# Two steps' input products of a GRU as twenty chunk products instead of twenty-one, with chains summed in banks of their own

### What is the reference?

```python
def cell(h, x):                       # x: [128, 512], h: [128, 512], 64 steps, f32
    gi = x @ W_ih + b_ih              # [128, 1536]: reset, update, new
    gh = h @ W_hh + b_hh
    i_r, i_z, i_n = jnp.split(gi, 3, axis=-1)
    h_r, h_z, h_n = jnp.split(gh, 3, axis=-1)
    r = jax.nn.sigmoid(i_r + h_r)
    z = jax.nn.sigmoid(i_z + h_z)
    n = jnp.tanh(i_n + r * h_n)
    return (1.0 - z) * n + z * h
...
x = x + all_states
```

### What does the change do?

The bilinear scheme has 20 products for a pair: 10 in each window. The four products 6, 2, 1 and 5 of the next pair stand in the second window, the others are spread as below. Two chains, `x` (1, 3, 4, 8, 11) and `y` (6, 2, 5, 7, 9), are each summed in a PSUM bank of their own; their partial sums go into several gates, so ACT copies the bank out at certain points (`snapshot`), and DVE adds the copies into the gates' banks. Both reset gates now use one bank, `ps_r`, and DVE adds into it after the state products of r. `a` starts from twice the update gate's bias, and `ps_d` from the bias. The output of an even step is now added after the next step's `reset_and_new`; that of an odd step stays ahead of the next `first_wholes`. The sums of x chunks are formed by POOL: two for the group OPENS, eight for FIRST, four for SECOND. In the first two pairs four products of the third pair are done ahead instead of five, and the setup of the factors makes 15 sums instead of 18. In the last pair the window with no next pair has six products, as before.

```diff
-SLOTS = 21
+SLOTS = 20
...
             def first_window(p, k, waits=False):
-                pe.wait_ge(chain_begun, p - 1)
-                pe.wait_ge(l_lo_ready[1], p - 1)
-                product(ps_r1, 16, waits=waits).then_inc(p16_done, 1)
-                product(ps_r0, 12, waits=waits)
-                product(ps_r0, 15, waits=waits)
-                pe.wait_ge(in_begun, 2 * p - 3)
-                product(ps_in, 11, waits=waits)
-                product(ps_in, 17, last=True, waits=waits)
-                pe.wait_ge(chain_16_kept, p - 1)
-                product(ps_r1, 1, waits=waits).then_inc(p1_done, 1)
-                pe.wait_ge(seed_z1_ready, p - 1)
-                product(ps_z1[k], 4, waits=waits)
-                product(ps_z1[k], 13, waits=waits)
-                product(ps_z0, 14, first=True, waits=waits)
-                product(ps_z0, 20, waits=waits).then_inc(first_inputs_done, 1)
-            def open_next(p, waits=False):
-                pe.wait_ge(l_lo_ready[0], p - 1)
-                product(ps_g, 3, first=True, waits=waits).then_inc(p3_done, 1)
-            def begin_next(p, waits=False):
-                pe.wait_ge(seed_r0_ready, p)
-                product(ps_r0, 2, waits=waits)
-                product(ps_r0, 6, waits=waits).then_inc(p26_done, 1)
-            def share_next(p, waits=False):
-                pe.wait_ge(p3_kept, p - 1)
-                product(ps_g, 10, waits=waits)
-                product(ps_g, 21, last=True, waits=waits).then_inc(g_done, 1)
-            def second_window(p, more=True, waits=False):
-                pe.wait_ge(chain_1_kept, p - 1)
-                pe.wait_ge(l_lo_ready[2], p - 1)
-                product(ps_r1, 5, waits=waits)
-                product(ps_r1, 19, waits=waits).then_inc(p519_done, 1)
-                pe.wait_ge(in_begun, 2 * p - 2)
+                x, a, y = ps_x[k], ps_x[1 - k], ps_y[k]
+                pe.wait_ge(x1_kept, p - 1)
+                pe.wait_ge(l_lo_ready[FIRST], p - 1)
+                product(x, 3, waits=waits).then_inc(p3_done, 1)
+                pe.wait_ge(y5_kept, p - 1)
+                product(y, 7, last=True, waits=waits)
+                pe.wait_ge(seed_r_ready, 2 * p - 1)
+                product(ps_r, "b1", waits=waits)
+                pe.wait_ge(x3_kept, p - 1)
+                product(x, 4, waits=waits).then_inc(p4_done, 1)
+                product(ps_r, "b2", waits=waits)
+                pe.wait_ge(seed_d_ready, p - 1)
+                product(ps_d, 10, waits=waits)
+                pe.wait_ge(x4_kept, p - 1)
+                product(x, 8, last=True, waits=waits)
+                pe.wait_ge(seed_in_ready, 2 * p)
+                product(ps_in, "c1", waits=waits)
+                product(ps_in, "c2", last=True, waits=waits)
+                pe.wait_ge(seed_a_ready, p - 1)
+                product(a, "a", waits=waits).then_inc(first_inputs_done, 1)
+            def open_y(p, k, waits=False):
+                pe.wait_ge(l_lo_ready[OPENS], p - 1)
+                product(ps_y[k], 6, first=True, waits=waits).then_inc(p6_done, 1)
+            def go_on_with_y(p, k, waits=False):
+                pe.wait_ge(y6_kept, p - 1)
+                product(ps_y[k], 2, waits=waits).then_inc(p2_done, 1)
+            def open_x(p, k, waits=False):
+                pe.wait_ge(z_ready, 2 * p - 1)
+                product(ps_x[k], 1, first=True, waits=waits)
+            def third_of_y(p, k, waits=False):
+                pe.wait_ge(y2_kept, p - 1)
+                return product(ps_y[k], 5, waits=waits)
+            def second_window(p, k, more=True, waits=False):
+                x, y = ps_x[k], ps_y[k]
                 if more:
-                    open_next(p + 1)
-                    begin_next(p + 1)
-                product(ps_in, 7, waits=waits)
-                product(ps_in, 9, last=True, waits=waits)
+                    open_y(p + 1, 1 - k)
+                pe.wait_ge(l_lo_ready[SECOND], p - 1)
+                product(x, 11, last=True, waits=waits)
+                pe.wait_ge(y7_kept, p - 1)
+                product(y, 9, last=True, waits=waits)
                 if more:
-                    share_next(p + 1)
-                pe.wait_ge(chain_519_kept, p - 1)
-                product(ps_r1, 8, waits=waits)
-                product(ps_r1, 18, waits=waits).then_inc(second_inputs_done, 1)
+                    go_on_with_y(p + 1, 1 - k)
+                    open_x(p + 1, 1 - k)
+                pe.wait_ge(seed_r_ready, 2 * p)
+                product(ps_r, "e1", waits=waits)
+                if more:
+                    third_of_y(p + 1, 1 - k)
+                product(ps_r, "e2", waits=waits)
+                pe.wait_ge(seed_in_ready, 2 * p + 1)
+                product(ps_in, "f1", waits=waits)
+                product(ps_in, "f2", last=True, waits=waits).then_inc(second_inputs_done, 1)
...
+            def snapshot(to, bank_, kept):
+                copy(to, bank_[:, :]).then_inc(kept, 1)
...
+            def keep_x1(p, k, first=False):
...
+                snapshot(x1_copy, ps_x[k], x1_kept)
+            def keep_x3_and_x4(p, k, first=False):
                 act.wait_ge(p3_done, p - 1)
...
+                snapshot(x3_copy, ps_x[k], x3_kept)
+                act.wait_ge(z_ready, 2 * p)
+                seed(ps_d, BIAS_Z, seed_d_ready)
+                seed(ps_in, BIAS_IN, seed_in_ready)
+                act.wait_ge(p4_done, p - 1)
...
+                snapshot(x4_copy, ps_x[k], x4_kept)
...
+            def first_step(p, turn, k, more=True, first=False):
                 t = 2 * p
-                act.wait_ge(p1_done, p - 1)
-                copy(chain_2, ps_r1[:, :]).then_inc(chain_1_kept, 1)
                 act.wait_ge(first_inputs_done, p + 1)
-                round_left(2, p, turn, k)
-                reset_gate(t, ps_r0)
...
+                snapshot(y7_copy, ps_y[k], y7_kept)
+                round_left(SECOND, p, turn, k)
...
+                reset_gate_of_pair(t)
                 if more:
-                    act.wait_ge(r_ready, t + 1)
-                    seed(ps_r0, BIAS_R, seed_r0_ready)
-                    round_left(0, p + 1, turn + k, 1 - k)
+                    round_left(OPENS, p + 1, turn + k, 1 - k)
+                seed_next_reset_gate(t)
...
                 new_gate(t)
-                update_gate(t, ps_z0)
-                act.wait_ge(p519_done, p - 1)
-                copy(chain_1, ps_r1[:, :]).then_inc(chain_519_kept, 1)
+                update_gate(t, ps_x[1 - k])
                 if more:
-                    keep_p3(p + 1)
+                    act.wait_ge(p6_done, p)
...
+                    snapshot(y6_copy[1 - k], ps_y[1 - k], y6_kept)
+                seed(ps_in, BIAS_IN, seed_in_ready)
+                if more:
+                    act.wait_ge(p2_done, p)
+                    snapshot(y2_copy, ps_y[1 - k], y2_kept)
                 new_state(t)
             def second_step(p, turn, k, more=True):
                 t = 2 * p + 1
+                act.wait_ge(second_inputs_done, p + 1)
+                snapshot(x11_copy, ps_x[k], x11_kept)
                 if more:
-                    seed(ps_z1[1 - k], BIAS_Z, seed_z1_ready)
-                    act.wait_ge(second_inputs_done, p + 1)
-                    round_left(1, p + 1, turn + k, 1 - k)
-                reset_gate(t, ps_r1)
+                    snapshot(y5_copy, ps_y[1 - k], y5_kept)
+                    act.wait_ge(x11_kept, p - 1)
+                    seed(ps_x[k], BIAS_Z, seed_a_ready, 2.0)
+                    round_left(FIRST, p + 1, turn + k, 1 - k)
+                reset_gate_of_pair(t)
+                if more:
+                    seed_next_reset_gate(t)
+                    keep_x1(p + 1, 1 - k)
                 new_gate(t)
...
-                update_gate(t, ps_z1[k])
-                keep_chain_16(p + 1)
+                update_gate(t, ps_d)
+                keep_x3_and_x4(p + 1, 1 - k)
                 new_state(t)
...
             def first_wholes(p, k):
-                dve.wait_ge(chain_16_kept, p - 1)
+                t = 2 * p
                 dve.wait_ge(first_inputs_done, p + 1)
-                tt(ps_in[:, :], ps_in[:, :], chain_1, sub).then_inc(in_whole, 1)
-                dve.wait_ge(chain_1_kept, p - 1)
-                tt(chain_2, ps_z1[k][:, :], chain_2, sub).then_inc(z0_part_ready, 1)
-                dve.wait_ge(z0_part_ready, p - 1)
-                tt(ps_z0[:, :], ps_z0[:, :], chain_2, add).then_inc(z0_whole, 1)
-            def second_wholes(p, k):
-                dve.wait_ge(chain_519_kept, p - 1)
+                dve.wait_ge(y7_kept, p - 1)
+                tt(y7_copy, y7_copy, ps_x[k][:, :], sub).then_inc(a_begun, 1)
+                dve.wait_ge(a_begun, p - 1)
+                tt(y7_copy, y7_copy, ps_d[:, :], sub).then_inc(a_part_ready, 1)
+                dve.wait_ge(r_sum_ready, t + 1)
+                dve.wait_ge(x3_kept, p - 1)
```

(255 more changed lines are left out.)

336 lines of the change are left out of this document (143 added, 193 removed).

### What does the profiler show before the change?

The page is one execution under the profiler, slowest core; times in us unless marked ns, Lnnn a source line. Parts: engine busy times, 40 slices in busy tenths (PEclk is TensorE's granted clock), DMA queues, the critical chain, the costliest instruction groups (busy, mean ns, idle before and its releaser), DMA issues. The chain is left out here.

```text
span 1029.7 us, 13794 instructions
## 1 busy us (share of the span) xinstructions
PE 1022.6 (99%) x4375; PEld 820.6 (80%) x4375; DVE 675.6 (66%) x1455; ACT 541.7 (53%) x1235; POOL 281.2 (27%) x463
## 2 busy tenths in 40 slices
PE   9999999999999999999999999999999999999998
PEld 6888888888888888888888888888888888888886
DVE  6898666566575666665765656666656666566675
ACT  7655455554554554555545545545455455455452
POOL 2002322323323323223233233232332332322320
PEclk9999999999999999999999999999999999999999
DMA  9330110110101101101011011011010110110100
GB/s 336 94 102 21 42 42 21 41 32 29 41 20 41 41 20 41 40 21 41 29 32 41 20 41 41 20 41 35 26 41 24 37 41 20 41 41 20 41 32 21
DMA packets 24682, 45.08 MB, mean 44 GB/s; under 512 B 2508, under 2 KB 3020, under 8 KB 24664
## 3 DMA queue, kind: packets, MB, share of 16 engines
q1 hardware_dynamic: 24352, 44.57, 13.0%
q10 hardware_dynamic: 312, 0.29, 0.1%
HBM read 28.07 MB, written 16.78 MB: 44 GB/s over the span
## 5 line engine op out<-in xcount | busy, mean ns | idle before, releaser
L750 POOL TENSOR_TENSOR l_lo<-sums,l_hi 128x256 fp32r<-128x256 f32 (+1 forms) x90 | 91.6, 1018 | 408.6 <-ACT l_hi L535 357.9
L535 ACT ACTIVATE hT<-hT_blocks 32x128 f32<-32x128 f32 x441 | 135.3, 307 | 64.2 <-DVE hT_blocks L836 59.8
L873 DVE TENSOR_TENSOR scratch<-scratch,ps_hn 128x512 f32<-128x512 f32 x64 | 44.0, 688 | 159.5 <-PE ps_hn L327 159.5
L611 ACT ACTIVATE scratch<-scratch 128x512 f32<-128x512 f32 x64 | 40.5, 632 | 179.6 <-DVE scratch L875 179.6
L844 DVE COPY hT<-hT_blocks 32x128 f32<-32x128 f32 x567 | 123.4, 218 | 8.9
L327 PE MATMUL ps_r<-w_hi,l_hi 128*128 128x512 f32 x316 | 125.5, 398 | 1.0 <-ACT w_hi L535 0.9
L327 PE MATMUL ps_r<-w_hi,l_lo 128*128 128x512 f32 x316 | 125.6, 399 | 0.0
L327 PE MATMUL ps_r<-w_lo,l_hi 128*128 128x512 f32 x316 | 125.2, 397 | 0.2 <-DVE w_lo L832 0.2
L327 PE MATMUL ps_r<-wh_hi,hT_hi 128*128 128x512 f32 x256 | 101.3, 396 | 0.1
L327 PE MATMUL ps_r<-wh_hi,hT_lo 128*128 128x512 f32 x256 | 101.3, 396 | 0.0
L327 PE MATMUL ps_hn<-wh_hi,hT_hi 128*128 128x512 f32 x256 | 101.2, 396 | 0.0
(11 more groups left out here) (130 smaller groups left out, 2165.5 us busy)
## 6 DMA issues: line engine op xcount, KB each, us to landing
x_raw<-x_t SPq DMA_DIRECT2D x63, 256.0 KB, 2.6
out_t<-out_both SPq DMA_DIRECT2D x63, 256.0 KB, 2.1
raw<-w_ih SPq DMA_DIRECT2D x11, 512.0 KB, 5.5
raw<-w_hh SPq DMA_DIRECT2D x4, 512.0 KB, 9.6
raw<-w_ih SPq DMA_DIRECT2D x6, 256.0 KB, 4.4
out_both<-w_hh SPq DMA_DIRECT2D x1, 512.0 KB, 9.9
scratch<-w_hh SPq DMA_DIRECT2D x1, 512.0 KB, 10.8
hT<-cond_t SPq DMA_DIRECT2D x1, 256.0 KB, 9.0
```

Source lines behind the costliest of these rows:

```text
L535: return nc.scalar.activation(to, what, ACT.Copy)
L611: nc.scalar.activation(n_gate, n_gate, ACT.Tanh).then_inc(n_ready, 1)
L750: return tt(to, what, hi.bitcast(f32), sub)
L873: tt(n_gate, n_gate, ps_hn[:, :], mult).then_inc(r_ghn_ready, 1)
```

### How long did it take before?

| | before |
|---|---|
| time, median of 3 (lowest, highest) | 1030.38 us (1029.86, 1030.72) |
| the profiled execution: its time, its span | 1031.55 us, 1029.7 us |
| PE busy, instructions | 1022.6 us (99%), 4375 |
| DVE busy, instructions | 675.6 us (66%), 1455 |
| ACT busy, instructions | 541.7 us (53%), 1235 |
| POOL busy, instructions | 281.2 us (27%), 463 |
| all idle time of PE that ended on another engine | 1.2 + 0.9 + 0.2 us, each once |
| mean granted TensorE clock | 0.997 |

### Faster or slower?

Faster: a run takes 1.8% less time than it did.

| | before | changed |
|---|---|---|
| time, median (lowest to highest), 4 runs each | 1030.31 us (1029.86 to 1030.72) | 1010.94 us (1010.55 to 1012.08) |
| ratio, 95% interval | | 0.9815 (0.9803 to 0.9827) |
| span of the profiled execution | 1029.7 us | 1009.0 us |

The account below looks back on a forecast made before the run. TensorE's matmul starts, 0.233 us apart, were taken to set the time. 0.70 - 0.2 - 2 x 0.05 = 0.4 us in 29 pairs, 11.6 us, plus 0.7 ahead, less 1 for setup: 11 us less, 1019 us, between 1010 and 1028.

Parts of the forecast that it names:

- The saving of 21 us: Second windows of 29 pairs and once ahead of them: three matmuls fewer each, 30 x 0.70 = 21 us saved.
- the 9.7 us set against it: Forecast losses: 0.2 us and 2 x 0.05 us of waits in each of 29 pairs, plus 1 us for setup.
- the pace, not the duration: On TensorE, a matmul costs the spacing of starts, 0.233 us, not the 0.40 us shown; three make 0.70 us.
- the times of the new chain: Add into `a` whole at 5.5 us of the first step; block moves 3.5 to 3.6, `hT_lo` 6.8 us into windows.
- a stall of 0.2 us: First step of each pair: z matmuls wait for DVE's add into `a`, whole at 5.5 us; 0.2 us lost.
- 0.05 us more in each of two windows: End of each window: `hT_lo`'s first half ready at 6.8 us, weights wanted at 6.8; 0.05 us of stall.
- the setup: Setup, where copies wait on factor pieces: 1 us of the saving given back.
- a state that comes 0.4 us late in both windows: Copies, thirteen DVE adds a pair and longer POOL sums delay the state, cancelling the gain: about 1034 us; slower: chance 0.07.

### Why was the prediction right, and which terms were too large?

The measured 1010.94 us lies in the range of 1010 to 1028 us, but less than 1 us from its lower end: 19.4 us were gained where 11 were forecast. The saving of 21 us was right; the 9.7 us set against it were about five times too much.

**The main cause, outright.** The changed kernel is faster because it starts 90 matmuls fewer at 0.2333 us each, 21.0 us, and gives only about 1.9 us of it back. The kernel before with nothing but one product (three matmuls) fewer in 29 pairs took 1010.7 us, as fast as the whole change (1010.94) within its scatter; the changed kernel with one product put back in 29 pairs took 1031.24 us, where the kernel before takes 1030.0. The gain goes and comes with the product. The rearrangement by itself costs about 1.9 us: 1.2 us more in that last comparison, and 0.7 us for the 3 matmuls that the kernel with the product put back starts fewer. The lighter setup and the separate banks gain nothing that the times show.

**Right: the pace, not the duration.** A matmul is shown with 0.40 us, but starts come every 0.2333 us. By 0.40 us the product would have been worth 36 us; it was worth 20 to 21. The Trainium skill has a price by spacing too, in "TensorE: Matmul & The Clock Gate", Back-to-back issue gap, where the spacing of matmuls with a weight load each is set by both operations; it gives 131 ns for 512 columns in such a stream and 216 ns for a matmul by itself. This trace, with f32 operands, has 233 ns, longer than both, and the measured spacing decides; no run here shows why it is longer.

**Right: the times of the new chain.** Two chains of work grow by the change. In the first step of a pair DVE adds into the reset and new gates' banks and then into the update bank `a`, which the first z (update gate) matmul adds to. In each window ACT copies a bank out after the fourth product, ahead of the block moves that transpose the new state. The prediction put the end of the add into `a` at 5.5 us into the first step (measured 5.49), the block moves at 3.5 to 3.6 us into the window (3.6) and the first half of the low part of the state at 6.8 us (start 6.4 and about 0.4 for the first of two operations).

**Wrong: what those times cost.** This is the step that failed: "with the wait's delay I estimate a stall of 0.2 us", and 0.05 us more in each of two windows; together 0.3 us a pair, 8.7 us. Measured were 0.05 us a pair at the z matmuls and nothing in the windows, 1.4 to 1.5 us. The 0.2 us is near the 0.18 us by which the z weight load came late, and that is not yet TensorE's loss. The runs show that the first 0.13 us of lateness are free. Except for the row said to be once, each holds for all such loads between 60 and 949 us within 0.02 us, but for one or two windows around the third and fourth pair:

| the weight load that waited | late by | second matmul behind it late by |
|---|---|---|
| changed kernel, r weights after a window | 0.09 us | 0.00 us |
| changed kernel, z weights waiting for `a` | 0.18 us | 0.05 us |
| changed kernel, r weights at the third pair, once | 0.61 us | 0.48 us |
| one more ACT copy ahead of the block moves | 0.60 us | 0.47 us |
| second window of nine products | 0.80 us | 0.67 us |

The loss is the lateness less 0.13 us in the last four. While the pace holds, a load (0.19 us) starts with the matmul ahead of it and 0.23 us before its own, so it has some time to spare; why 0.13 us of that are free, and not more or less, the runs do not show. In the changed kernel's trace a late load starts at 492.95 and its matmul at 493.01, so before the 0.19 us of the load are over. The Trainium skill states that as possible, in "TensorE: Matmul & The Clock Gate", Architectural detail: a matmul can begin before its weight load completes. The recorded start of that next matmul agrees with it.

**Too large: the setup.** 1 us was given back for copies that wait on factor pieces; the changed kernel loses 0.5 us once, at the first state product of the third pair, where ACT rounds one more factor piece (0.62 us) ahead of the block moves. No run took this piece out, but one more ACT copy at the same place in every window made the same delay (0.47 us against 0.48). That makes 21.0 - 1.4 - 0.5 = 19.1 us, against 19.4 us measured.

**The rival that it named, a state that comes 0.4 us late in both windows (1034 us), did not occur,** but it was near. With one more copy of 0.52 us ahead of the block moves, the kernel took 1038.08 us: 0.48 us in each of 57 windows, so all but about 0.04 us of the copy was paid. With one product more left out of the second window of 28 pairs (nine instead of ten) it took 1010.17 us, 0.8 us less, where the pace alone would have given 19.6 us less. After this change the pace of the matmuls and the chain of the state set the second window's length alike.

**The wait for `a` is avoidable.** With that add moved ahead of the adds that wait for the r products, the z loads are on time and the kernel took 1009.2 us.

### What carries over to other kernels?

Price a matmul by the spacing of starts, and a wait by how late the next start comes, not by how late the operand is: a weight load starts 0.23 us ahead of its matmul here, and 0.13 us of a delay of it cost nothing. When work is taken from the engine that sets the time, work out the chain that it had been hiding with the same care; here a product was worth 0.70 us a pair with eleven in the window, and about 0.03 us a pair (0.8 us in 28 pairs) with ten. Among several adds on one engine, put the one whose inputs are there first ahead of those that wait.

### What did the runs show of the hardware?

A weight load of the f32 products may come 0.13 us late at no cost, and what goes beyond that is paid in full: 0.05, 0.48, 0.47 and 0.67 us for loads 0.18, 0.61, 0.60 and 0.80 us late.

The granted clock at the start differs between executions of the same or nearly the same opening code. Windows of the first microseconds (window, its length, busy time of PE, PEld, DVE, ACT and POOL, granted clock, DMA share, GB/s), the kernel before:

```profile
4.00:8.00 4.00, 2.81 (x8) 1.23 (x7) 2.00 (x2) 2.91 (x6) 1.43 (x3) 0.92 1.05 386
8.00:12.00 4.00, 4.00 (x13) 3.09 (x13) 3.94 (x7) 3.27 (x4) 0.00 (x0) 0.65 1.05 395
```

and the changed kernel:

```profile
4.00:8.00 4.00, 2.95 (x9) 1.14 (x7) 2.10 (x3) 2.91 (x6) 1.43 (x3) 1.00 1.03 362
8.00:12.00 4.00, 4.00 (x19) 3.08 (x18) 3.83 (x7) 3.28 (x4) 0.00 (x0) 1.00 1.05 401
```

At a mean of 0.65 of 2.4 GHz (so partly at 1.2 GHz) PE did 13 matmuls in 4 us instead of 19, right after a stretch in which it had waited for its first data. Six starts of 0.2333 us are 1.4 us, the difference ahead of the first state product. The profiled execution of the kernel before was 1031.55 us, its median 1030.31; the kernel before with a product fewer had 0.57 there in its profiled execution of 1012.13 us (mean granted clock 0.997), while others of its executions took 1009.55 and 1009.86 (0.999). The 13 executions of the kernel before that stood beside the experiments had 0.999 or 1.000, so the medians there are not set by this. This is why spans of single profiles were not subtracted to the microsecond here. Both profiles with the lower clock have the opening of the kernel before, and none of the five with the changed opening shows it; what decides was not tried, and that the changed opening has a part in it is not ruled out.
